# Splitting the first layer of a mixture of experts between ScalarE and VectorE, with a new order of all steps

## The chip, the cores and the metric

The kernel runs on the eight cores of one Trainium2 chip, each core on four of the 32 batch elements, with no exchange between them. The metric is the device time in microseconds of the slowest core. Profiles are of one execution and show its slowest core.

## What is computed

Each batch element is 256 tokens of 128 features. It goes through a gated recurrent attention (part A) and a layer norm; then through a causal attention with 16 heads of 8 (part B) with residual and layer norms; and last through eight experts of which each token uses two (part M). All eight experts are computed for all tokens and weighted by gates, most of which are zero:

```python
nx2 = _layernorm(x, ln2_w, ln2_b)
for e in range(N_EXPERTS):                      # 8
    h = gelu(nx2 @ fc1_w[e].T + fc1_b[e])       # 512 hidden features, exact gelu
    y = h @ fc2_w[e].T + fc2_b[e]
    moe_out = moe_out + y * dense_gates[..., e:e + 1]
out = _layernorm(x1 + x + moe_out)
```

## The kernel before

A core keeps four batch elements in flight, A0 to A3, B0 to B3 and M0 to M3 being their three parts. The order of all work is written out by hand in one string, `SCHEDULE`. A token such as `M1.up7` is a step of part M of element 1, unit 7. Each engine walks the same string and issues, in that order, its own share of each step; steps without a share on an engine are passed over. So the string sets, for each engine, an in-order queue; semaphores hold the engines together. If an instruction at the head of an engine's queue waits, all behind it wait.

Part A: `proj`, `gf`, `gp` (projections, the gates' tanh, exp and ln), `y`, `yt`, `kty`, `ht`, `ok` (chunked states), `softmax`, `qet`, `r`, `ov`, `og`, `ot`, `pr`, `x1`. Part B: `x1c`, `nht` (layer norm), `pqk`, `sc` 0 to 11 (scores in PSUM, whose row maxima VectorE takes by a reduction, L1111; with the last of them it writes the maxima in three parts, L1115 to L1121), `mt` (TensorE transposes these parts, and a DMA puts them where the scores need them), `s` 0 to 11 (scores once more, exponential on ScalarE, L1326), `av`, `tr`, `at`, `pr2`, `nh2` (second layer norm, its transpose), `lg`, `gate` (eight small steps on VectorE), `gt`. Part M: `up` 0 to 15, `b2`, `down` 0 to 15, `end0`, `end1`.

A unit of `up` is half of an expert's 512 hidden features: unit u belongs to expert u // 2. TensorE makes two products of 128 by 128 by 256 in f32, each of them two passes, into one PSUM bank, bank 7 for even units and bank 6 for odd ones, and signals `s_f1_ps`. ScalarE drains the bank by two gelus of 256 columns, each with its column of the bias, into `hx` (L1366 to L1370) and signals `s_h_raw`; TensorE waits for the drain of unit u - 2 before it fills the bank again (L843). `down` uses the same two banks for the second layer, so it begins after all sixteen units (`b2`, L853); VectorE multiplies its result by the gate and adds it to `acc` (L1200). In the first 160 us no unit runs, since A0 to A3 and B0 come first; then M0's and M1's units lie among steps of A3, B1, B2 and B3, and M2's and M3's at the end, with little beside them. `W0.w0` and `W0.w1` are two products whose result nobody uses.

The functions of ScalarE need tables, which are loaded ahead of the first function of another set (ACT_TABLE_LOAD). GpSimd takes small roots and masks. SyncE issues the DMAs. One helper issues every matmul, at L508.

Of the kernel before, what the change touches and what calls it, by code (L numbers as in the profile page):

```python
# [33 lines left out]
ALU = mybir.AluOpType  # L34
# [6 lines left out]
H, DK, M = 8, 16, 64  # L41
# [24 lines left out]
A0.proj A1.proj A0.gf A0.kt A0.pt0 A1.gf A0.gp A1.kt A1.pt0 A1.gp A0.y0 A0.y1 A0.pt1 A1.y0 A1.y1 A1.pt1 A0.dv A0.yt0  # L66
A0.yt1 A0.kty0 A1.dv A1.yt0 A0.kty1 A0.kty2 A1.yt1 A0.ht0 A0.ht1 A1.kty0 A1.kty1 A1.kty2 A0.ht2 A1.ht0 A1.ht1 A0.ok0
A1.ht2 A0.ok1 A1.ok0 A1.ok1 A0.softmax0 A0.softmax1 A0.qet0 A0.qet1 A0.r0 A0.r1 A1.softmax0 A0.ov0 A0.ov1 A1.softmax1
A1.qet0 A0.og A0.ot A0.pr A0.x1 A2.proj A1.qet1 A2.gf A2.kt B0.x1c W0.w0 W0.w1 A2.pt0 A1.r0 A1.r1 A1.ov0 A2.gp A1.ov1
B0.nht A1.og A2.y0 A2.y1 A2.pt1 B0.pqk A2.dv A1.ot A1.pr A1.x1 A2.yt0 A2.yt1 A2.kty0 A2.kty1 B0.sc0 A2.kty2 B0.sc1  # L70
A2.ht0 A2.ht1 A2.ht2 B0.sc2 B0.sc3 A2.ok0 B0.sc4 B0.sc5 A2.ok1 B0.sc6 B0.sc7 A2.softmax0 B0.sc8 B0.sc9 A2.softmax1
A2.qet0 A2.qet1 B0.sc10 B0.sc11 A2.r0 A2.r1 B0.mt A2.ov0 A2.ov1 A2.og B0.s0 B0.s1 B0.s2 B0.s3 B0.s4 B0.av0 B0.s5 B0.s6
B0.s7 A2.ot B0.s8 B0.av1 A2.pr B0.s9 B0.s10 B0.av2 B0.s11 A2.x1 A3.proj B0.av3 B1.x1c B0.tr0 B0.tr1 B0.at A3.gf A3.kt
B0.pr2 A3.pt0 B0.nh2 M0.up0 A3.gp B1.nht M0.up1 M0.up2 A3.y0 A3.y1 A3.pt1 B0.lg B1.pqk A3.dv A3.yt0 B0.gate A3.yt1
M0.up3 A3.kty0 A3.kty1 A3.kty2 M0.up4 M0.up5 A3.ht0 A3.ht1 M0.up6 B1.sc0 B1.sc1 M0.up7 B1.sc2 A3.ht2 B1.sc3 A3.ok0
B1.sc4 A3.ok1 B1.sc5 B1.sc6 A3.softmax0 A3.softmax1 M0.up8 M0.up9 B1.sc7 B1.sc8 A3.qet0 A3.qet1 M0.up10 B1.sc9 B1.sc10
A3.r0 B1.sc11 A3.r1 B0.gt M0.up11 A3.ov0 B1.mt M0.up12 M0.up13 M0.up14 M0.up15 B1.s0 B1.s1 A3.ov1 A3.og M0.b2 B1.s2
M0.down0 B1.s3 B1.s4 B1.av0 B1.s5 B1.s6 M0.down1 B1.s7 B1.s8 B1.av1 B1.s9 B1.s10 B1.av2 A3.ot B2.x1c B1.s11 M0.down2
# [36 lines left out]
def build(nc, x_tok, x_T, k_proj, k_gates, k_gsa, k_attn, k_masks, bv, bo, fc1, fc1_b, fc2, fc2_b, out):  # L115
    ctx = ExitStack()
    with ctx:
# [239 lines left out]
        s_b2_ps = sem("b2_ps")  # L357
        s_acc_ready = sem("acc_ready")
        s_f1_ps = sem("f1_ps")
        s_h_raw = sem("h_raw")  # L360
        s_y_ps = sem("y_ps")
        s_y_acc = sem("y_acc")
        s_varm_ready = sem("varm_ready")
# [1243 lines left out]
```

## Time and profile before

| | us |
|---|---|
| runs | 370.03, 371.11, 391.29 |
| median | 371.11 |
| the profiled execution | 369.5 |
| span of its slowest core, first to last instruction | 367.3 |
| spans of all eight cores | 363.7 to 367.3 |
| mean granted clock of TensorE, by core | 0.923 to 0.930 |

The span of the profiled execution is 2.2 us shorter than its time; what lies around it is start and end. Rows give times from the span's start. A busy share is that of one engine's instructions. An engine's idle time is put down to whoever released it.

### The profile page before, as it was taken

How to read it: one execution, taken by the hardware profiler on the slowest of the kernel's cores; microseconds unless marked ns; L12 is line 12 of the kernel's file. 1: busy time of each engine (PE TensorE's matmuls, PEld its weight loads, DVE VectorE, ACT ScalarE, POOL GpSimd, SP SyncE). 2: the span in 40 equal slices, each digit the busy share in tenths (PEclk: the TensorE clock that was granted, in tenths of full speed). 3: DMA queues.
4: the chain of work that ended last, by engine and by line, in shares of the span. 5: the costliest groups of instructions: out<-in, count | busy, mean ns of one | idle time of the engine just before them, and what ended most of it. 6: DMA issues, size and time to landing. Idle time of an engine off the chain costs nothing.

```text
span 367.3 us, 6903 instructions; the slowest of 8 cores (363.7 to 367.3 us)
## 1 busy us (share of the span) xinstructions
PE 311.5 (85%) x2808; PEld 243.1 (66%) x2808; DVE 201.3 (55%) x565; ACT 171.4 (47%) x303; POOL 86.0 (23%) x126
## 2 busy tenths in 40 slices
PE   3849997388777798569999998789999999999894
PEld 3515857265664666338757887677879877996694
DVE  0444695343869623547995448789553425442133
ACT  1595221146311136559745742378652678318600
POOL 2839423343432031520120310710000001000000
PEclk9998997588789759969999999999999999999999
DMA  6300000000149000000200002002000000000000
GB/s 168 83 0 2 2 2 4 0 29 2 35 143 355 28 0 17 0 0 21 66 2 4 2 3 78 10 3 83 19 2 4 0 2 14 3 2 15 0 2 14
DMA packets 7835, 11.17 MB, mean 30 GB/s; under 512 B 700, under 2 KB 7036, under 8 KB 7548
## 3 DMA queue, kind: packets, MB, share of 16 engines
q1 hardware_dynamic: 7804, 10.74, 9.7%
q8 instruction: 22, 0.36, 0.4%
q14 instruction: 9, 0.07, 0.1%
HBM read 6.97 MB, written 0.52 MB: 20 GB/s over the span
## 4 chain that ended last, share of the span: by engine, by line
PE 59%; DVE 21%; ACT 14%; issue 2%; POOL 1%; DMA 1%; POOLq 0%; SPq 0%; ACTq 0%; DVEq 0%
PE ps L508 55%; ACT hx L1368 4%; DVE nmax_attn L1111 3%; ACT L1368 2%; DMA k_proj<-in_k_proj 1%; DVE arena L990 1%; DVE arena L991 1%; ACT L1251 1%; DVE arena L986 1%; PE ps L789 1%; DVE arena L979 1%; POOL arena L1464 1%; DVE at_attn L905 1%; DVE arena L998 1%; DVE acc L1200 1%
## 5 line engine op out<-in xcount | busy, mean ns | idle before, releaser
L508 PE MATMUL ps<-arena 64*64 64x64 f32 (+11 forms) x890 | 57.1, 259 | 7.0 <-DVE arena L926 3.3
L508 PE MATMUL ps<-fc2s,hx 128*128 128x128 f32 x512 | 61.2, 276 | 0.2
L508 PEld LDWEIGHTS ps<-fc2s,hx 128*128 128x128 f32 x512 | 59.2, 192 | 1.0 <-DVE acc L1200 0.6
L1368 ACT ACTIVATE hx<-ps,fc1bs 128x256 f32<-128x256 f32 x128 | 53.1, 471 | 13.1 <-PE ps L508 12.4
L508 PEld LDWEIGHTS ps<-arena 64*64 64x64 f32 (+5 forms) x890 | 41.2, 148 | 17.7 <-issue 11.3
L1200 DVE SCALAR_TENSOR_TENSOR acc<-ps,gatesm,acc 128x128 f32<-128x128 f32 x64 | 22.3, 350 | 41.5 <-PE ps L508 41.3
L508 PE MATMUL ps<-nx2T_attn,fc1s 128*128 128x256 f32 x128 | 32.8, 395 | 1.5 <-ACT nx2T_attn L1349 0.7
L508 PE MATMUL ps<-QK_attn 96*128 96x128 bf16 (+3 forms) x192 | 28.9, 257 | 3.3 <-DVE nmax_attn L1111 2.6
L508 PE MATMUL ps<-k_masks 128*128 128x256 bf16 (+1 forms) x96 | 30.8, 321 | 0.0
L1326 ACT ACTIVATE pT_attn<-ps 128x512 f32<-128x512 f32 x36 | 20.3, 597 | 17.3 <-PE ps L508 17.1
L508 PEld LDWEIGHTS ps<-nx2T_attn,fc1s 128*128 128x128 f32 x128 | 23.3, 196 | 6.4 <-ACT hx L1368 2.4
L508 PEld LDWEIGHTS ps<-QK_attn 96*128 96x128 bf16 (+1 forms) x192 | 15.1, 102 | 15.3 <-DVE nmax_attn L1111 8.2
L1111 DVE TENSOR_REDUCE nmax_attn<-ps 128x2 f32<-128x512 f32 (+1 forms) x36 | 23.4, 682 | 1.9 <-PE ps L508 1.7
L1368 ACT ACT_TABLE_LOAD x8 | 10.3, 1283 | 19.5 <-PE ps L508 19.4
L1492 POOL TENSOR_TENSOR rstdm<-mvm,eps 128x2 f32<-128x2 f32 x4 | 0.8, 194 | 71.7 <-DVE mvm L1213 71.7
L508 PE MATMUL ps<-arena,fc1s 128*128 128x256 f32 x64 | 16.0, 392 | 0.8 <-DVE acc L1200 0.4
L508 PE MATMUL ps<-nx2T_odd,fc1s 128*128 128x256 f32 x64 | 15.5, 380 | 1.2 <-ACT hx L1368 1.2
L1276 ACT ACTIVATE arena<-arena 128x512 f32<-128x512 f32 x6 | 3.8, 630 | 26.9 <-DVE arena L991 26.9
L1457 POOL TENSOR_TENSOR arena<-arena 128x512 f32<-128x512 f32 x6 | 7.6, 1270 | 33.7 <-ACT arena L1276 33.7
L1430 POOL TENSOR_TENSOR arena<-arena,k_gates 128x512 f32<-128x512 f32 x12 | 12.2, 1039 | 14.0 <-DVE arena L915 14.0
L508 PEld LDWEIGHTS ps<-arena,fc1s 128*128 128x128 f32 x64 | 10.9, 189 | 5.4 <-ACT hx L1368 2.8
L508 PEld LDWEIGHTS ps<-nx2T_odd,fc1s 128*128 128x128 f32 x64 | 11.5, 190 | 3.0 <-ACT hx L1368 1.6
(328 smaller groups left out, 531.4 us busy)
## 6 DMA issues: line engine op xcount, KB each, us to landing
QK_attn<-pT_attn SPq DMA_DIRECT2D x18, 128.0 KB
fc1s<-in_fc SPq DMA_DIRECT2D x1, 2048.0 KB, 9.6
fc2s<-in_fc SPq DMA_DIRECT2D x1, 2048.0 KB, 13.8
arena<-arena SPq DMA_DIRECT2D x6, 128.0 KB
k_gates<-in_k_gates SPq DMA_DIRECT2D x1, 517.0 KB, 6.8
out_dram<-xo SPq DMA_DIRECT2D x4, 128.0 KB, 1.8
arena<-in_x_T SPq DMA_DIRECT2D x3, 128.0 KB, 2.7
arena<-in_x_tok SPq DMA_DIRECT2D x3, 128.0 KB, 2.1
```

The lines of the kernel that those rows point to most:

```text
L508: return nc.tensor.matmul(o, l, r, start=start, stop=stop, skip_group_check=onto)
L789: last = nc.tensor.transpose(tiles(S.bank[2], g), S.oT2[:, g, t * 128:(t + 1) * 128], ident[:])
L905: last = V.tensor_scalar(o[:, t, :], x[:, t, :], stats[:, t, 0:1], root[:, t:t + 1], ALU.subtract, ALU.mult)
L979: V.tensor_tensor(L.kstate[:, c], L.bank[HT_BANK[c]][:, 0:128].unsqueeze(1).broadcast_to([128, HP, 128]), blockmask[:].unsqueeze(2).broadc ...
L986: V.scalar_tensor_tensor(L.okE[:, t, :], L.bank[1 + t], -0.125, L.E[:, t, :], ALU.mult, ALU.mult)\
L1111: V.tensor_reduce(o, S.bank[u % 2].rearrange("p (h n) -> p h n", h=n), AX_X, ALU.max).then_inc(S.s_s_max, 1)
L1200: V.scalar_tensor_tensor(acc[:, t, :], bank[6 + (u + 1) % 2][:, 0:128], gatesm[:, t, e:e + 1], acc[:, t, :], ALU.mult, ALU.add).then_inc(s ...
L1276: X.activation(L.okE[:, t, :], L.okE[:, t, :], ACT.Exp).then_inc(L.s_exp_ready, 1)
L1326: X.activation(S.pT[:, g % 2, w, :], S.bank[u % 2], ACT.Exp).then_inc(S.s_p_ready, 1)
L1368: last = X.activation(hx[:, e, f, :], bank[6 + (u + 1) % 2][:, k * N:(k + 1) * N], ACT.Gelu, bias=fc1bs[:, e * FC + f:e * FC + f + 1])
L1430: P.tensor_tensor(L.qbd[:, g], L.qk2[:, 0, t * 128:(t + 1) * 128].unsqueeze(1).broadcast_to([128, 4, 128]), headmask[:, 4 * g:4 * g + 4].u ...
L1457: P.tensor_tensor(L.thf[:, t, :], L.okE[:, t, :], L.E[:, t, :], ALU.mult).then_inc(L.s_qe_ready, 1)
```

## The change

The even units of `up` stay as they are: ScalarE adds the bias and takes the gelu, 256 columns at a time. For the odd units VectorE adds the bias column from PSUM into `hx`, in two instructions of 256 columns, and signals `s_h_dve`, upon which TensorE may fill the bank again. A new step, `gelu` e, lets ScalarE take the gelu of both halves at once, 512 columns, from `hx` into `hx`, and signals `s_h_gelu`, for which `down` of that expert waits. ScalarE's instructions for an expert go from four to three, and VectorE gets two. `b2` waits for the last drain of either engine. The whole order is new, also where no unit runs, and `W0.w0` and `W0.w1` aren't called. In the diff, the order is cut to the stretches that matter below.

```diff
 SCHEDULE = """
-A0.proj A1.proj A0.gf A0.kt A0.pt0 A1.gf A0.gp A1.kt A1.pt0 A1.gp A0.y0 A0.y1 A0.pt1 A1.y0 A1.y1 A1.pt1 A0.dv A0.yt0
-A0.yt1 A0.kty0 A1.dv A1.yt0 A0.kty1 A0.kty2 A1.yt1 A0.ht0 A0.ht1 A1.kty0 A1.kty1 A1.kty2 A0.ht2 A1.ht0 A1.ht1 A0.ok0
-A1.ht2 A0.ok1 A1.ok0 A1.ok1 A0.softmax0 A0.softmax1 A0.qet0 A0.qet1 A0.r0 A0.r1 A1.softmax0 A0.ov0 A0.ov1 A1.softmax1
-A1.qet0 A0.og A0.ot A0.pr A0.x1 A2.proj A1.qet1 A2.gf A2.kt B0.x1c W0.w0 W0.w1 A2.pt0 A1.r0 A1.r1 A1.ov0 A2.gp A1.ov1
...
-B0.pr2 A3.pt0 B0.nh2 M0.up0 A3.gp B1.nht M0.up1 M0.up2 A3.y0 A3.y1 A3.pt1 B0.lg B1.pqk A3.dv A3.yt0 B0.gate A3.yt1
-M0.up3 A3.kty0 A3.kty1 A3.kty2 M0.up4 M0.up5 A3.ht0 A3.ht1 M0.up6 B1.sc0 B1.sc1 M0.up7 B1.sc2 A3.ht2 B1.sc3 A3.ok0
-B1.sc4 A3.ok1 B1.sc5 B1.sc6 A3.softmax0 A3.softmax1 M0.up8 M0.up9 B1.sc7 B1.sc8 A3.qet0 A3.qet1 M0.up10 B1.sc9 B1.sc10
-A3.r0 B1.sc11 A3.r1 B0.gt M0.up11 A3.ov0 B1.mt M0.up12 M0.up13 M0.up14 M0.up15 B1.s0 B1.s1 A3.ov1 A3.og M0.b2 B1.s2
...
-M0.down9 M0.down10 M0.down11 B1.nh2 B3.x1c B2.sc0 M0.down12 M0.down13 M0.down14 M0.down15 B2.sc1 B2.sc2 M1.up0 M1.up1
-B3.nht B2.sc3 B1.lg B2.sc4 B2.sc5 M1.up2 M1.up3 B2.sc6 B2.sc7 B3.pqk B2.sc8 M1.up4 B2.sc9 M1.up5 M1.up6 B1.gate
-M0.end0 M1.up7 B2.sc10 M1.up8 B2.sc11 M1.up9 M1.up10 B3.sc0 M1.up11 M1.up12 M0.end1 B2.mt B1.gt M1.up13 B3.sc1 B3.sc2
-M1.up14 M1.up15 B3.sc3 B2.s0 B3.sc4 B2.s1 M1.b2 M1.down0 M1.down1 B2.s2 B3.sc5 B3.sc6 B2.s3 M1.down2 B3.sc7 B3.sc8
...
-M1.down12 B2.pr2 B3.s4 B3.av0 B3.s5 B3.s6 M1.down13 M1.down14 B3.s7 B3.s8 B3.av1 B3.s9 B2.nh2 B3.s10 M1.down15 B2.lg
-B3.av2 B3.s11 M2.up0 M2.up1 B3.av3 M1.end0 M2.up2 M2.up3 B3.tr0 M2.up4 M2.up5 B3.tr1 M2.up6 M2.up7 B3.at B2.gate
-M1.end1 M2.up8 M2.up9 B3.pr2 M2.up10 M2.up11 M2.up12 M2.up13 B3.nh2 M2.up14 M2.up15 B2.gt B3.lg M2.b2 M2.down0
...
-M2.down13 M2.down14 M2.down15 M3.up0 M3.up1 M3.up2 M3.up3 M3.up4 M3.up5 M3.up6 M3.up7 M3.up8 M2.end0 M2.end1 M3.up9
-M3.up10 M3.up11 B3.gate B3.gt M3.up12 M3.up13 M3.up14 M3.up15 M3.b2 M3.down0 M3.down1 M3.down2 M3.down3 M3.down4
...
+A0.proj A1.proj A0.gf A1.gf A0.kt A0.pt0 A0.gp A1.kt A1.pt0 A1.gp A0.y0 A0.y1 A0.pt1 A1.y0 A1.y1 A0.dv A0.yt0 A0.yt1
+A0.kty0 A0.kty1 A1.pt1 A0.kty2 A0.ht0 A0.ht1 A1.dv A0.ht2 A0.ok0 A0.ok1 A1.yt0 A0.softmax0 A1.yt1 A1.kty0 A1.kty1
+A1.kty2 A1.ht0 A0.softmax1 A0.qet0 A0.qet1 A1.ht1 A1.ht2 A0.r0 A0.r1 A1.ok0 A1.ok1 A1.softmax0 A1.softmax1 A0.ov0
+A0.ov1 A0.og A0.ot A0.pr A1.qet0 A1.qet1 A0.x1 A2.proj A2.gf A2.kt B0.x1c A1.r0 A1.r1 A2.pt0 A1.ov0 B0.nht A2.gp
+A1.ov1 A1.og A2.y0 A2.y1 A2.pt1 B0.pqk A2.dv A1.ot A2.yt0 A1.pr A2.yt1 A1.x1 A2.kty0 B0.sc0 B0.sc1 A2.kty1 B0.sc2
...
+A3.kt B0.pr2 A3.pt0 B0.nh2 B1.nht M0.up0 A3.gp M0.up1 M0.up2 M0.gelu0 B0.lg A3.y0 A3.y1 A3.pt1 B1.pqk M0.up3 A3.dv
+A3.yt0 B0.gate A3.yt1 M0.up4 M0.gelu1 A3.kty0 A3.kty1 M0.up5 A3.kty2 A3.ht0 M0.up6 M0.gelu2 A3.ht1 M0.up7 A3.ht2
+B1.sc0 B1.sc1 A3.ok0 A3.ok1 B1.sc2 B1.sc3 A3.softmax0 A3.softmax1 M0.up8 M0.gelu3 M0.up9 B1.sc4 A3.qet0 B1.sc5 M0.up10
+M0.gelu4 M0.up11 B1.sc6 B1.sc7 M0.up12 B1.sc8 B1.sc9 A3.qet1 B1.sc10 B0.gt B1.sc11 A3.r0 A3.r1 M0.gelu5 M0.up13 B1.mt
+M0.up14 M0.gelu6 A3.ov0 M0.up15 M0.gelu7 B1.s0 A3.ov1 B1.s1 M0.b2 M0.down0 M0.down1 B1.s2 M0.down2 A3.og B2.x1c B1.s3
...
+M0.down5 B1.tr1 B2.pqk M0.down6 M0.down7 B1.at B1.pr2 M0.down8 A3.pr M0.down9 M0.down10 B1.nh2 M0.down11 A3.x1 B2.sc0
+B2.sc1 M0.down12 B3.x1c B2.sc2 M0.down13 M0.down14 B2.sc3 B2.sc4 M0.down15 B2.sc5 M1.up0 B3.nht B2.sc6 B1.lg M1.up1
+B2.sc7 B2.sc8 M1.up2 M1.gelu0 M1.up3 B3.pqk M1.up4 M1.gelu1 M1.up5 B2.sc9 B2.sc10 M1.up6 M1.gelu2 M1.up7 B1.gate
+M1.up8 M1.gelu3 M1.up9 B2.sc11 M1.up10 M1.gelu4 M1.up11 M1.up12 M1.gelu5 B1.gt B3.sc0 B3.sc1 B2.mt M1.up13 M0.end0
+B3.sc2 M1.up14 B3.sc3 M1.gelu6 M1.up15 B2.s0 M0.end1 B2.s1 B3.sc4 M1.gelu7 B3.sc5 M1.b2 M1.down0 B2.s2 B3.sc6 M1.down1
+M1.down2 M1.down3 B2.s3 M1.down4 B3.sc7 B3.sc8 B2.s4 B2.av0 B2.s5 B2.s6 B3.sc9 B3.sc10 B2.s7 B2.s8 B2.av1 B2.s9 B2.s10
...
+M1.down14 M1.down15 B2.lg M1.end0 M1.end1 B3.av2 B3.s11 M2.up0 M2.up1 B3.av3 M2.up2 M2.gelu0 B3.tr0 M2.up3 M2.up4
+M2.gelu1 B3.tr1 M2.up5 B3.at M2.up6 M2.gelu2 M2.up7 B3.pr2 M2.up8 M2.gelu3 M2.up9 M2.up10 M2.gelu4 M2.up11 M2.up12
+M2.gelu5 B3.nh2 B2.gate M2.up13 M2.up14 M2.gelu6 B2.gt M2.up15 B3.lg M2.gelu7 M2.b2 M2.down0 M2.down1 M2.down2
+M2.down3 M2.down4 M2.down5 M2.down6 M2.down7 M2.down8 M2.down9 M2.down10 M2.down11 M2.down12 M2.down13 M2.down14
+M2.down15 M3.up0 B3.gate M3.up1 M3.up2 M3.gelu0 M3.up3 M3.up4 M3.gelu1 M3.up5 B3.gt M3.up6 M3.gelu2 M3.up7 M3.up8
+M2.end0 M3.gelu3 M3.up9 M3.up10 M3.gelu4 M3.up11 M3.up12 M2.end1 M3.gelu5 M3.up13 M3.up14 M3.gelu6 M3.up15 M3.gelu7
+M3.b2 M3.down0 M3.down1 M3.down2 M3.down3 M3.down4 M3.down5 M3.down6 M3.down7 M3.down8 M3.down9 M3.down10 M3.down11
...
 """
...
-        s_h_raw = sem("h_raw")
+        s_h_act = sem("h_act")
+        s_h_dve = sem("h_dve")
+        s_h_gelu = sem("h_gelu")
         s_y_ps = sem("y_ps")
         s_y_acc = sem("y_acc")
         s_varm_ready = sem("varm_ready")
...
 
             return i * per + k
 
+        def h_read(m, u):
+
+
+            return (s_h_dve if u % 2 else s_h_act), nth(m, NE, u // 2 + 1)
+
         def first(i):
 
             return isinstance(i, int) and i == 0
...
                         pe.wait_ge(s_y_acc, nth(m - 1, NU, NU))
                     pe.wait_ge(s_nx2t_ready, nth(m))
                 elif u >= 2:
-                    pe.wait_ge(s_h_raw, nth(m, NU, u - 1))
+                    pe.wait_ge(*h_read(m, u - 2))
                 for k in range(2):
                     f = 2 * pair + k
                     last = mm(bank[6 + (u + 1) % 2][:, k * N:(k + 1) * N], fc1s[:, e, f * 128:(f + 1) * 128], kept[m].nx2T)
...
 
                 S = attn[m]
                 pe.wait_ge(s_gt_ready, nth(m))
-                pe.wait_ge(s_h_raw, nth(m, NU, NU))
+                pe.wait_ge(*h_read(m, NU - 2))
+                pe.wait_ge(*h_read(m, NU - 1))
                 for t in range(T):
                     last = mm(tiles(bank[6], t), kept[m].gT[:, t, :], fc2bs[:])
                 last.then_inc(s_b2_ps, 1)
...
 
                 e, t = divmod(u, T)
                 if t == 0:
-                    pe.wait_ge(s_h_raw, nth(m, NU, 2 * e + 2))
+                    pe.wait_ge(s_h_gelu, nth(m, NE, e + 1))
                 if u >= 2:
                     pe.wait_ge(s_y_acc, nth(m, NU, u - 1))
                 elif u == 1:
...
                 V.tensor_copy(gatesm[:], kept[m].gates[:, :, 0:NE])
                 V.tensor_tensor(acc[:], kept[m].x12[:], by_tile(bank[6][:, 0:N]), ALU.add).then_inc(s_acc_ready, 1)
 
+            def up(m, u):
+
+
+                e, pair = divmod(u, 2)
+                if not pair:
+                    return
+                dve.wait_ge(s_f1_ps, nth(m, NU, u + 1))
+                if u == 1 and not first(m):
+                    dve.wait_ge(s_y_ps, nth(m - 1, NU, NU))
+                for k in range(2):
+                    f = 2 * pair + k
+                    last = V.tensor_scalar(hx[:, e, f, :], bank[6 + (u + 1) % 2][:, k * N:(k + 1) * N],
+                                           fc1bs[:, e * FC + f:e * FC + f + 1], None, ALU.add)
+                last.then_inc(s_h_dve, 1)
+
             def down(m, u):
 
                 e, t = divmod(u, T)
...
                 ("A", "og"): og_, ("A", "ot"): ot, ("A", "pr"): pr, ("A", "x1"): x1_,
                 ("B", "x1c"): x1c_, ("B", "nht"): nht, ("B", "pqk"): pqk, ("B", "sc"): sc, ("B", "tr"): tr,
                 ("B", "pr2"): pr2, ("B", "nh2"): nh2, ("B", "lg"): lgs, ("B", "gate"): gate, ("B", "gt"): gt,
-                ("M", "b2"): b2, ("M", "down"): down, ("M", "end0"): end, ("M", "end1"): centre_m})
+                ("M", "b2"): b2, ("M", "up"): up, ("M", "down"): down, ("M", "end0"): end, ("M", "end1"): centre_m})
 
         @block.scalar
         def _(act):
...
             def up(m, u):
 
                 e, pair = divmod(u, 2)
+                if pair:
+                    return
                 if u == 0 and first(m):
                     act.wait_ge(s_expert_consts_in, 16 * N_EXPERT_CONSTS)
                 act.wait_ge(s_f1_ps, nth(m, NU, u + 1))
...
                     f = 2 * pair + k
                     last = X.activation(hx[:, e, f, :], bank[6 + (u + 1) % 2][:, k * N:(k + 1) * N], ACT.Gelu,
                                         bias=fc1bs[:, e * FC + f:e * FC + f + 1])
-                last.then_inc(s_h_raw, 1)
+                last.then_inc(s_h_act, 1)
+
+            def gelu(m, e):
+
+                act.wait_ge(*h_read(m, 2 * e + 1))
+                X.activation(hx[:, e, 2:4, :].rearrange("p f n -> p (f n)"), hx[:, e, 2:4, :].rearrange("p f n -> p (f n)"), ACT.Gelu)\
+                    .then_inc(s_h_gelu, 1)
 
             in_order({
                 ("A", "proj"): proj, ("A", "gf"): gf, ("A", "gp"): gp, ("A", "dv"): dv_, ("A", "yt"): yt,
                 ("A", "softmax"): softmax, ("A", "qet"): qet, ("A", "ot"): ot,
                 ("B", "nht"): nht, ("B", "pqk"): pqk, ("B", "mt"): mt, ("B", "s"): exps, ("B", "av"): av, ("B", "at"): at_, ("B", "nh2"): nh2,
-                ("B", "lg"): lgs, ("M", "up"): up})
+                ("B", "lg"): lgs, ("M", "up"): up, ("M", "gelu"): gelu})
 
         @block.gpsimd
         def _(pool):
```

## Rows read from the trace of the kernel before

**Rows 1.** The page: busy time of three engines; the chain by engine.

```profile
PE 311.5 (85%) x2808; PEld 243.1 (66%) x2808; DVE 201.3 (55%) x565; ACT 171.4 (47%) x303; POOL 86.0 (23%) x126
...
PE 59%; DVE 21%; ACT 14%; issue 2%; POOL 1%; DMA 1%; POOLq 0%; SPq 0%; ACTq 0%; DVEq 0%
```

**Rows 2.** Busy time by stretch: us, then TensorE, its loads, VectorE, ScalarE, GpSimd.

```profile
167.17:197.69 30.52, 29.74 (x328) 22.34 (x327) 27.90 (x71) 20.73 (x39) 4.77 (x8) 1.00 0.09 27
...
231.88:255.77 23.89, 21.26 (x141) 17.84 (x140) 19.89 (x63) 15.76 (x32) 8.88 (x10) 1.00 0.12 34
...
297.70:314.29 16.59, 15.75 (x94) 12.80 (x87) 6.72 (x30) 14.55 (x36) 0.98 (x2) 1.00 0.03 8
...
329.71:347.15 17.44, 16.04 (x66) 11.23 (x67) 3.62 (x17) 14.34 (x33) 0.89 (x2) 1.00 0.03 8
```

**Rows 3.** The chain of waits in M3: start, us, what.

```profile
330.88 0.85 ACT hx L1368 x2
...
331.77 1.15 PE ps L508 x4
...
332.94 0.85 ACT hx L1368 x2
```

**Rows 4.** Timeline of M3: start, us, engine; in brackets the idle time before.

```profile
331.77 1.59 PEld L508 LDWEIGHTS ps<-arena,fc1s 128*128 128x128 f32 x8 [0.47 <-ACT hx L1368]
...
332.94 1.70 ACT L1368 ACTIVATE hx<-ps,fc1bs 128x256 f32<-128x256 f32 x4 [0.36 <-PE ps L508]
```

**Rows 5.** ScalarE's groups by line: xcount, busy us, mean ns, idle before.

```profile
L1368 ACT ACT_TABLE_LOAD x8 | 10.3, 1283 | 19.5 <-PE ps L508 19.4
...
L1276 ACT ACTIVATE arena<-arena 128x512 f32<-128x512 f32 x6 | 3.8, 630 | 26.9 <-DVE arena L991 26.9
```

**Rows 6.** Timeline of VectorE: two additions of a column bias in B2.pqk.

```profile
222.00 0.48 DVE L1085 TENSOR_SCALAR qkf_attn<-ps,k_attn 128x256 f32<-128x256 f32 x1
...
222.40 0.47 DVE L1086 TENSOR_SCALAR qkf_attn<-ps,k_attn 128x256 f32<-128x256 f32 x1
```

**Rows 7.** Timeline of VectorE in M0's stretch.

```profile
167.17 1.29 DVE L953 SCALAR_TENSOR_TENSOR arena<-arena 128x512 f32<-128x512 f32 x2 [7.20 <-ACT arena L1258]
...
197.51 0.18 DVE L1118 CAST mparts_attn<-mpb_attn 128x32 f32<-128x32 bf16 x1
...
198.21 0.41 DVE L1181 COPY gT_attn<-ps 128x256 f32<-128x256 f32 x1
```

**Rows 8.** Timeline of VectorE in M1's stretch.

```profile
230.81 0.28 DVE L1065 COPY arena<-x 128x256 f32<-128x256 f32 x1
...
231.88 0.68 DVE L1111 TENSOR_REDUCE nmax_attn<-ps 128x4 f32<-128x512 f32 x1
...
252.07 0.48 DVE L1209 BATCH_NORM_STATS2 bnm<-acc 128x6 f32<-128x128 f32 x2
...
252.81 1.25 DVE L1111 TENSOR_REDUCE nmax_attn<-ps 128x2 f32<-128x512 f32 x2
...
255.59 0.18 DVE L1118 CAST mparts_attn<-mpb_attn 128x32 f32<-128x32 bf16 x1
```

**Rows 9.** Timeline of VectorE in M2's stretch.

```profile
303.73 0.16 DVE L1168 TENSOR_SCALAR gd_attn<-gd_attn 128x2 f32<-128x2 f32 x1
...
305.79 0.60 DVE L905 TENSOR_SCALAR xo<-acc,mvm,rstdm 128x128 f32<-128x128 f32 x2
...
307.46 0.43 DVE L1136 TENSOR_TENSOR arena<-ps,boB 128x256 f32<-128x256 f32 x1 [1.08 <-PE ps L508]
...
309.13 0.39 DVE L1145 TENSOR_TENSOR arena<-arena 128x256 f32<-128x256 f32 x1
...
310.38 0.60 DVE L905 TENSOR_SCALAR arena<-arena 128x128 f32<-128x128 f32 x2 [0.86 <-POOL arena L1477]
```

**Rows 10.** Timeline of VectorE before A0.og.

```profile
64.06 0.42 DVE L1015 SCALAR_TENSOR_TENSOR arena<-arena,ps 128x256 f32<-128x256 f32 x1 [3.55 <-PE ps L508]
```

**Rows 11.** TensorE's weight loads in M1's stretch: total us, times, longest.

```profile
PEld ps L508 <- ACT hx L1368: 1.6, 1, 1.6
```

## What the change will do

> **What bounds the kernel now.** I read the busy shares first. TensorE's matmuls stand at 85% of the span, VectorE at 55%, ScalarE at 47% [rows 1]: no engine is full over the whole, so what counts is who is waited for in each stretch. The chain of waits that ended last says that 59% of the span is TensorE, 21% VectorE and 14% ScalarE, so ScalarE, which the change relieves, holds the smallest share of the three.
>
> Next, the stretches in which first-layer units (M.up) run [rows 2]. They are of two kinds. In the last two, 297.7 to 314.3 (M2) and 329.7 to 347.2 (M3), little but units runs: ScalarE is busy for 14.55 of 16.59 and 14.34 of 17.44 us, VectorE for 6.72 and 3.62. In the other two (M0 between 167 and 198, M1 between 232 and 256) the units lie among the attention of other batch elements, and there VectorE is the fullest after TensorE: 27.90 of 30.52 us and 19.89 of 23.89 us, idle for 2.62 and 4.00.
>
> In M3 the chain of waits shows a loop [rows 3]: four matmul passes take 1.15 us, then ScalarE's two gelus 0.85 us, then the next four passes, so that a period is 332.94 - 330.88 = 2.06 us. It is the loop of one bank: bank 7 is filled, waits 0.02 us, is drained, waits 0.04 us, and is filled again. Bank 6 makes the same loop behind it. TensorE loads weights for 1.59 of the 2.06 us and then stands for 0.47 us until ScalarE has drained bank 7, and ScalarE drains for 1.70 and waits 0.36 us [rows 4]. Neither engine is full; the two banks are.
>
> On this the Trainium skill has a rule: page Perfetto Trace Analysis, section Optimization Strategy, says that a gap which repeats on the engine that should be full can mean that there is no room for the next tile. The repeated 0.47 us is such a gap and the trace agrees. By the rule a second engine that drains doesn't help, as no third bank is added.
>
> **The change part by part.** *The drain of the odd unit, in M3 and M2.* ScalarE gives up two gelus (0.85 us a pair [rows 3]); VectorE takes two additions of a column bias, 256 columns each, from PSUM. The same instruction stands in the attention: two in a row take 0.40 + 0.47 = 0.87 us [rows 6]. Bank 6's loop becomes 1.15 + 0.02 + 0.87 + 0.04 = 2.08 us, bank 7's stays 2.06. So a stretch of eight experts gains nothing: 0 us. The cover for the odd bank is gone only if VectorE comes late.
>
> *The gelu of 512 columns.* The nearest row is the exponential of 512 columns from and to SBUF, 0.63 us [rows 5]. In each period ScalarE has 2.06 - 0.85 = 1.21 us between two even drains, and the order puts gelu(e) behind up(2e+2), so it fits: 0 us. It waits for VectorE's addition, and behind it on ScalarE stand the next even drain and, at the end of M0, the exponentials of B1; TensorE's down(2e) waits for it, but down starts only when all sixteen units are drained. ScalarE's work falls by 32 x (0.85 - 0.63) = 7.0 us in all, VectorE's grows by 32 x 0.87 = 27.8 us (201.3 to 229).
>
> *Table loads.* Following ScalarE's functions through the old order (tanh, abs and exp in one set, ln in a second, gelu in a third) gives the 23 loads of the trace, eight of them before gelus [rows 5]. The new order gives 25: M1.gelu7 now lies between B2.s1 and B2.s2 and costs two more, 2.57 us, in a stretch where ScalarE is free half of the time and TensorE has M1.down to do. Cost 0, up to 2.6 us if B2.s2 is then late; in M3 the first load goes, but it was hidden behind the first fill, so 0.
>
> *VectorE's queue in M0.* B1 goes on when VectorE has written the last part of its row maxima (start 197.51), 30.3 us after it began y0 of A3 (167.17) [rows 7], and for 27.90 of the 30.52 us up to the end of that it worked. The new order puts up1, up3, up5, up7, up9 and up11 ahead of that point, 6 x 0.87 = 5.2 us, and gT's copy, 0.41 [rows 7]: 5.6 us more. Idle time can take between nothing and all of 2.62 us; I take half, since some gaps are waits between dependent steps: +4.3 us (3.0 to 5.6). Against it TensorE has filled up12 and up13 by then instead of after it, 2 x 0.80 = 1.6 us, while part of A3.ov moves behind; I take back 1.0 (0 to 2.0). Net +3.3 us, from +1.0 to +5.6.
>
> *VectorE's queue in M1.* The same path runs from B2's first reduction (231.88) to its last part (255.59) [rows 8], with 4.00 us idle. The order puts up1 to up9 into it (5 x 0.87 = 4.35), B3.x1c, which stood ahead of it (1.07, from 230.81 to 231.88), and takes M0.end0 out (0.74, from 252.07 to 252.81) [rows 8]: +4.7 us; half of the idle absorbs 2.0. Net +2.7 us, from +0.7 to +4.7. What ScalarE gives back here is one wait of TensorE for a gelu, 1.6 us [rows 11]; it stands in a stretch paced by VectorE, so I count it in the lower bound of the sum only.
>
> *VectorE's queue in M2.* Between two odd drains VectorE has 2.06 - 0.87 = 1.19 us. B3.tr's two short steps fit. B3.pr2 takes from 307.46 to 309.13, 1.67 us: 0.5 too much. B3.nh2 (0.39 and 0.60) and B2.gate (303.73 to 305.79, 2.06) [rows 9] now stand together between the drains of up11 and up13: 3.05 us, 1.9 too much. In the old trace the same steps cost nothing, since only ScalarE drained. TensorE has the transposes and one even fill to do meanwhile: +2.4 us, from +0.6 to +3.5 (if lg is late too).
>
> *M3.* B3.gate comes ahead of up1, whose fill ends some 1.95 us after the stretch begins (1.15 and half of 1.59, [rows 3, 4]); the gate (2.06, [rows 9]) ends at about 2.1: +0.2 us, from -0.5 to +1.0. M2.end0 and end1 fit between drains.
>
> *The order of the first 160 us* has no unit in it. A0 now runs ahead of A1, and two warm-up matmuls go. The most it can give is the 3.55 us that VectorE waits before A0.og [rows 10]; but A1's two ok steps and softmax now stand on VectorE ahead of og, about as much, so I take -0.5 us, from -3.5 to +2.0.
>
> **The sum.** 0 + 0 + 0 + 3.3 + 2.7 + 2.4 + 0.2 - 0.5 = +8.1 us. The profiled execution took 369.5 us (span 367.3 and 2.2 around it), 1.6 below the median of 371.1, so 369.5 + 8.1 = 377.6 us. The ends: +1.0 + 0.7 + 0.6 - 0.5 - 3.5 - 1.6 = -3.3 us, and 5.6 + 4.7 + 3.5 + 1.0 + 2.0 + 2.6 = +19.4 us.
>
> **Rivals.**
> *TensorE's own pace (faster).* If two engines that drain let the banks alternate at the pace of the weight loads, a period falls from 2.06 to 1.6 us: 8 x 0.46 = 3.7 us in each of M2 and M3, 7.4 together; with the 1.6 us of M1 and half of VectorE's costs (-4.2) the sum is 369.5 - 7.4 - 1.6 + 4.2 = 364.7, and with VectorE's costs hidden 360.5. For it: ScalarE is the busiest drain there [rows 2]. Against it: the loop of a bank holds one fill and one drain in turn whoever drains [rows 3]. It decides if even drains begin less than 2.0 us apart. The Trainium skill, page Perfetto Trace Analysis, section Identifying the Most-Contended Engine, ranks engines by occupancy and would work on the fullest first. By it ScalarE, at 82% of M3 against 64% for weight loads, would be what to relieve; the loop in the trace speaks against it. Chance 0.20.
>
> *VectorE has room (no change).* The idle 2.62 and 4.00 us take all but little of the drains, TensorE fills its gaps with units moved forward, and M2's steps lie beside fills: 369 to 373 us. For it: in M1 idle and added time are nearly equal. Against it: M0, where they are not. Chance 0.17.
>
> *VectorE's queue holds all the others up (much slower).* It runs in order, so an addition whose fill is late also holds back the reductions behind it, whose banks TensorE waits for; then idle time absorbs nothing, and the upper ends come together: 369.5 + 5.6 + 4.7 + 3.5 + 1.0 = 384.3 us, more if the front loses. It decides where VectorE is idle, waiting for fills, between reductions of M0 and M1. Chance 0.13.
>
> **How the numbers follow.** The forecast's own case (371 to 383 us) has 0.50. A measurement of this kernel tells about 2% from no change: 363.7 and 378.5 us. Faster: 0.17, nearly all from the first rival. Slower: 0.22 of the forecast's own (its upper part) and 0.13 of the last, 0.35. Within 2%: the rest, 0.48. The range, 363 to 385, leaves out the lower part of the first rival and the tail of the last.
>
> **What would show it.** Right: a period of 2.06 to 2.1 us in M3 as before; VectorE near 229 us; 25 table loads; in M0 and M1 VectorE idle for less than 5% and the waits of TensorE for VectorE's reductions longer; M2's units over some 19 us instead of 16.6. Wrong: a period of 1.6 us in M3, or B1's and B2's last row-maximum parts as early as before. What would overthrow the sum without any of its steps is the front: there the new order can win or lose some microseconds that I can't read from the old trace.

## The result and the profile after

The changed kernel takes 383.88 us (median of 4 runs, 382.8 to 384.64) against 371.45 before: a ratio of 1.0353, 95% interval 1.0313 to 1.0394. It is slower, by 12.4 us where I forecast 6.5 over the median. The profiled execution took 382.8 us with a span of 380.6, so the spans differ by 13.3 us. (In some executions one die's granted clock was low throughout: the medians below count these executions too, the ratios and their intervals leave them out, the stages of e4 and e11 are read on undisturbed cores, and the medians of e6 and e11 are not used.)

The page of the changed kernel, first busy time by engine, then the chain by engine, then two groups (line, operation, xcount | busy us, mean ns | idle before):

```profile
PE 320.1 (84%) x2804; PEld 245.9 (65%) x2804; DVE 228.0 (60%) x629; ACT 165.4 (43%) x273; POOL 85.7 (23%) x126
...
PE 56%; DVE 32%; ACT 4%; issue 3%; DMA 2%; POOL 1%; SPq 0%; POOLq 0%; DVEq 0%
...
L1213 DVE TENSOR_SCALAR hx<-ps,fc1bs 128x256 f32<-128x256 f32 x64 | 27.9, 478 | 20.7 <-PE ps L517 20.4
...
L1402 ACT ACTIVATE hx<-hx 128x512 f32<-128x512 f32 x32 | 20.1, 628 | 3.2 <-DVE hx L1213 3.1
```

Beside [rows 1]: the work moved as computed, VectorE 228.0 us (forecast 229), a gelu of 512 columns 628 ns (0.63), 25 table loads (25). A share of the chain is a share of the span: on it ScalarE fell from 14% of 367.3 us to 4% of 380.6, 36 us less, and VectorE rose from 21% to 32%, 45 us more. TensorE's matmuls are busy for 8.6 us longer with the same passes but for W0's four: the mean granted clock is 0.911 on this core and was 0.930 on the one profiled before.

To place the time I cut every trace at four marks: ScalarE's nx2T copy of B0 (M0's units need it), that of B1, and the first pass of M1's, M2's and M3's b2. "Front" is the time of the first mark, M0 lies between the two copies, M1 from there to its b2, M2 and M3 between the b2s; 20.2 us follow in every kernel. Without the front they repeat on all eight cores within 0.2 us in the two kernels. The front differs by core (155.2 to 158.9 us before), so its median over the eight is shown too.

| kernel | front, profiled core (median) | M0 | M1 | M2 | M3 |
|---|---|---|---|---|---|
| before | 158.9 (156.9) | 72.5 | 30.0 | 52.9 | 32.9 |
| after | 163.9 (163.4) | 73.3 | 34.8 | 55.0 | 33.3 |
| difference | +5.0 (+6.5) | +0.8 | +4.8 | +2.2 | +0.5 |
| forecast | -0.5 | +3.3 | +2.7 | +2.4 | +0.2 |

The five add up to 13.3 us, the difference of the spans. M0 and M1 exchange work: M0.down11 and A3.x1 stand behind the copy of B1 now. Together they cost 5.6 us, forecast 6.0; taken singly, both lie outside the ranges that I gave (+1.0 to +5.6, +0.7 to +4.7).

Busy time by stretch, the columns as in [rows 2], with granted clock, DMA share and GB/s behind GpSimd's; first the kernel before (up to A0.og; then M0 and M1, each cut at ScalarE's mT copy behind the last row-maximum part):

```profile
0.00:64.06 64.06, 47.71 (x467) 33.74 (x468) 34.25 (x62) 26.39 (x33) 30.89 (x48) 0.94 0.16 37
...
158.91:198.22 39.31, 37.82 (x348) 27.41 (x349) 29.49 (x75) 26.67 (x46) 4.77 (x8) 0.92 0.07 21
198.22:231.42 33.20, 30.20 (x308) 25.50 (x307) 17.53 (x62) 15.72 (x30) 5.80 (x8) 1.00 0.08 26
231.42:257.00 25.58, 22.95 (x154) 19.35 (x152) 21.54 (x69) 17.42 (x35) 8.88 (x10) 1.00 0.11 32
```

and the changed one, the same stretches and M2's and M3's units:

```profile
0.00:69.07 69.07, 52.48 (x466) 34.51 (x466) 34.75 (x62) 26.27 (x33) 30.16 (x48) 0.88 0.14 34
...
163.91:205.49 41.58, 37.73 (x316) 27.71 (x317) 33.89 (x85) 26.41 (x42) 5.00 (x8) 0.93 0.07 20
205.49:237.22 31.73, 28.81 (x330) 24.48 (x329) 18.17 (x60) 14.23 (x26) 5.77 (x8) 1.00 0.09 27
237.22:267.49 30.27, 26.76 (x166) 21.61 (x165) 26.21 (x78) 15.85 (x30) 7.92 (x8) 0.94 0.09 27
...
308.10:327.10 19.00, 16.62 (x94) 12.65 (x87) 12.89 (x44) 13.06 (x28) 0.89 (x2) 1.00 0.03 7
...
342.67:360.43 17.76, 16.59 (x67) 11.23 (x67) 10.32 (x33) 10.44 (x24) 0.89 (x2) 1.00 0.02 7
```

Up to A0.og TensorE stands idle as long as before (64.06 - 47.71 = 16.4 us, then 16.6), but the same passes take 4.8 us more, at a clock of 0.88 instead of 0.94. VectorE, whose idle time I had counted on in M1, is idle for 4.0 us there as before (25.58 - 21.54, 30.27 - 26.21): nothing of it was used up.

### The profile page after: what moved, and what is told of

It reads as the page before. It is cut to its first block, busy times and chain, and to the rows that moved or that the text cites. A ratio compares the mean times of both kernels' runs of the same rounds, so it can differ in the third digit from the quotient of the medians.

```text
span 380.6 us, 6932 instructions; the slowest of 8 cores (377.8 to 380.6 us)
## 1 busy us (share of the span) xinstructions
PE 320.1 (84%) x2804; PEld 245.9 (65%) x2804; DVE 228.0 (60%) x629; ACT 165.4 (43%) x273; POOL 85.7 (23%) x126
## 4 chain that ended last, share of the span: by engine, by line
PE 56%; DVE 32%; ACT 4%; issue 3%; DMA 2%; POOL 1%; SPq 0%; POOLq 0%; DVEq 0%
PE ps L517 52%; DVE nmax_attn L1121 3%; DVE hx L1213 2%; DMA hx<-in_x_T 2%; DVE arena L1001 1%; DVE qkf_attn L1106 1%; DVE arena L989 1%; DVE arena L1000 1%; ACT hx L1395 1%; DVE arena L996 1%; DVE acc L1225 1%; DVE arena L936 1%; PE ps L798 1%; POOL arena L1497 1%; DVE arena L947 1%
## 5 line engine op out<-in xcount | busy, mean ns | idle before, releaser
L517 PEld LDWEIGHTS ps<-arena 64*64 64x64 f32 (+5 forms) x890 | 40.3, 140 | 17.1 <-issue 11.0
L1225 DVE SCALAR_TENSOR_TENSOR acc<-ps,gatesm,acc 128x128 f32<-128x128 f32 x64 | 22.1, 349 | 35.7 <-PE ps L517 35.3
L1395 ACT ACTIVATE hx<-ps,fc1bs 128x256 f32<-128x256 f32 x64 | 26.8, 470 | 34.4 <-PE ps L517 34.3
L1213 DVE TENSOR_SCALAR hx<-ps,fc1bs 128x256 f32<-128x256 f32 x64 | 27.9, 478 | 20.7 <-PE ps L517 20.4
L517 PE MATMUL ps<-QK_attn 96*128 96x128 bf16 (+3 forms) x192 | 29.8, 262 | 3.9 <-DVE nmax_attn L1121 3.6
L1402 ACT ACTIVATE hx<-hx 128x512 f32<-128x512 f32 x32 | 20.1, 628 | 3.2 <-DVE hx L1213 3.1
L517 PE MATMUL ps<-nx2T_odd,fc1s 128*128 128x256 f32 x64 | 17.4, 409 | 1.9 <-ACT hx L1395 1.2
```

The source lines that it names most:

```text
L517: return nc.tensor.matmul(o, l, r, start=start, stop=stop, skip_group_check=onto)
L1213: last = V.tensor_scalar(hx[:, e, f, :], bank[6 + (u + 1) % 2][:, k * N:(k + 1) * N], fc1bs[:, e * FC + f:e * FC + f + 1], None, ALU.add)
L1225: V.scalar_tensor_tensor(acc[:, t, :], bank[6 + (u + 1) % 2][:, 0:128], gatesm[:, t, e:e + 1], acc[:, t, :], ALU.mult, ALU.add).then_inc(s ...
L1395: last = X.activation(hx[:, e, f, :], bank[6 + (u + 1) % 2][:, k * N:(k + 1) * N], ACT.Gelu, bias=fc1bs[:, e * FC + f:e * FC + f + 1])
L1402: X.activation(hx[:, e, 2:4, :].rearrange("p f n -> p (f n)"), hx[:, e, 2:4, :].rearrange("p f n -> p (f n)"), ACT.Gelu)\
```

## The experiments

**The front.** e1 is the changed kernel with the old order up to B0.nh2.

```diff
-A0.proj A1.proj A0.gf A1.gf A0.kt A0.pt0 A0.gp A1.kt A1.pt0 A1.gp A0.y0 A0.y1 A0.pt1 A1.y0 A1.y1 A0.dv A0.yt0 A0.yt1
...
+A0.proj A1.proj A0.gf A0.kt A0.pt0 A1.gf A0.gp A1.kt A1.pt0 A1.gp A0.y0 A0.y1 A0.pt1 A1.y0 A1.y1 A1.pt1 A0.dv A0.yt0
...
```

> The changed kernel with the order of the kernel before up to B0.nh2 (the first 160 us, no unit in it) and the new order from there on. Theory: the trace of the changed kernel has B0's second transposed norm 5.0 us later than before, so the front is 5.0 of the 13.3 us; with the old front the time falls by about 5 us, to 378.9, and B0's norm lies near 159 again. Rival: the two profiles show different cores and different arrivals of the first loads, and the loss is all in VectorE's added work: no change, 383.9.

Measured: 378.26 us, ratio 1.0202 (1.0156 to 1.0248), 5.6 us below the changed kernel. Front 157.2 us (median over the cores), M0 to M3 as changed on six cores: 73.3, 34.8, 55.0, 33.3 (on the other two M0 and M1 are shorter, as told below). So the front costs some 5.6 us, and the rest of the change some 7.

e2 puts back only one of the front's moves.

```diff
-A0.proj A1.proj A0.gf A1.gf A0.kt A0.pt0 A0.gp
+A0.proj A1.proj A0.gf A0.kt A0.pt0 A1.gf A0.gp
```

> The changed kernel with one token moved: A1.gf stands behind A0.pt0 again, where it was before. Theory: 3.3 of the front's 5.0 us are there by A0.pt1 (36.28 against 33.01), since A0.kt and A0.pt0 wait behind A1.gf on TensorE, A0.gp's matmuls then run at half the clock (3.29 against 1.95 us) and all follows: 380.6. Rival: the front is lost because A1's ok and softmax stand ahead of A0.og, and the early delay is absorbed there: 383 to 384.

Measured: 381.8 us, ratio 1.0282 (1.0233 to 1.0331), by the ratios 2.6 us below the changed kernel, nearer to the theory's 3.3 than to its rival's 0 to 1. A0.pt1 begins at 32.0 us again (median over the cores; 34.6 changed, 32.1 before), A0.og at 65.8 (68.5 and 63.1). Half of the loss at A0.og goes with A1.gf. TensorE's timeline shows how, before:

```profile
21.42 1.95 PE L508 MATMUL ps<-arena,k_gsa 128*128 128x512 f32 x4 [1.72 <-DVE arena L947]
```

and after:

```profile
14.88 2.33 PE L517 MATMUL ps<-k_gates,fc2s 128*128 128x128 f32 x8
17.05 0.38 PE L555 MATMUL ps<-k_gates,arena 128*128 128x128 f32 x2
18.88 1.08 PE L517 MATMUL ps<-arena 128*64 128x256 f32 x8 [1.45 <-DVE arena L936]
22.45 3.29 PE L517 MATMUL ps<-arena,k_gsa 128*128 128x512 f32 x4 [2.48 <-DVE arena L957]
```

A1.gf (14.88) stands ahead of A0.kt (17.05). A0.gp comes a microsecond later, and its four passes take 3.29 us instead of 1.95. TensorE had waited 2.48 us instead of 1.72 ahead of them, and the granted clock from 20 to 24 us is 0.87 instead of 1.00.

e14 makes that one move in the kernel before.

```diff
-A0.proj A1.proj A0.gf A0.kt A0.pt0 A1.gf A0.gp
+A0.proj A1.proj A0.gf A1.gf A0.kt A0.pt0 A0.gp
```

> The kernel before with one step moved: A1.gf goes ahead of A0.kt and A0.pt0, as in the changed kernel. If that alone makes A0's chain late, A0.pt1 comes 2.5 us later (34.6 instead of 32.1, median over the cores) and the run takes 371 + 2.5 = 373.5 us. If it costs only together with the rest of the new order, 371 us.

Measured: 372.22 us against 370.03, ratio 1.0061 (1.0037 to 1.0086); A0.pt1 at 33.9, A0.og at 65.2, the first mark at 160.2 us (156.9 before). The move costs by itself, between 1.4 and 3.2 us by the interval.

e13 adds to e2 that A1's ok and softmax steps go behind A0.pr.

```diff
-A1.ok0 A1.ok1 A1.softmax0 A1.softmax1 A0.ov0 A0.ov1 A0.og A0.ot A0.pr A1.qet0
+A0.ov0 A0.ov1 A0.og A0.ot A0.pr A1.ok0 A1.ok1 A1.softmax0 A1.softmax1 A1.qet0
```

> The changed kernel with A1.gf put back behind A0.pt0, and besides A1's two ok steps and its two softmax steps moved from ahead of A0.ov to behind A0.pr. If these steps on VectorE are the other half of what the front lost, A0.og comes 2.5 us earlier than with A1.gf alone put back (median over the cores 65.8), at 63.2 us, and the run takes 381.8 - 3 = 379 us. If A1 has to pay for it later on, A0.og comes earlier and B0's nx2T doesn't: 381.8 us.

Measured: 389.78 us, ratio 1.0489 (1.0425 to 1.0553). A0.og comes at 63.0 us (median), 2.8 earlier than in e2 and as early as before. But the first mark comes at 169.3 us, 8.4 later than in e2, and the time misses both expectations by 8 us or more; that A1, now late, holds up what follows is argued from the order, not shown. VectorE's timeline of the changed kernel shows the steps ahead of A0.og that e13 moved:

```profile
62.67 0.69 DVE L996 SCALAR_TENSOR_TENSOR hx<-ps,hx 128x512 f32<-128x512 f32 x1 [0.45 <-PE ps L517]
...
67.29 1.46 DVE L1008 TENSOR_REDUCE fc2s<-hx 128x8 f32<-128x512 f32 x2
...
69.07 0.42 DVE L1025 SCALAR_TENSOR_TENSOR arena<-arena,ps 128x256 f32<-128x256 f32 x1
```

The wait of 3.55 us of [rows 10] is gone, filled by A1's steps, and A0.og begins 5 us later.

Yet these steps need not cost anything at A0.og. In e2 the cores run the same order at different clocks. On core 3 A0.og begins at 63.17 us, as early as before, with A1's steps still ahead of it; on core 1 it begins at 66.00 us. The stretch up to A0.og, on core 3 and then on core 1 (columns as above):

```profile
0.00:63.17 63.17, 48.09 (x466) 33.66 (x466) 34.65 (x62) 26.39 (x33) 30.08 (x48) 0.93 0.16 37
...
0.00:66.00 66.00, 50.78 (x466) 34.95 (x466) 34.77 (x62) 26.40 (x33) 30.07 (x48) 0.88 0.14 36
```

The same 466 passes are busy for 2.7 us longer at the lower clock, and A0.og is 2.8 us later. On the other six cores of e2 they are busy for 49.7 to 50.9 us, and A0.og begins at 64.8 to 66.9. So the other half of the loss goes with the clock at which these passes run. e14 shows the same of A1.gf: on the two of its cores whose passes are busy for 47.6 and 47.8 us, as before, A0.og begins at 64.5 and 63.9 us, on the other six, with 48.4 to 49.8 us, at 64.7 to 66.6. In the changed kernel no core has less than 49.5 us (46.9 to 47.7 before). TensorE's idle time up to that mark is 15 to 17 us on every core of all four kernels. Behind A0.og the changed front is some 1 us longer than before (median over the cores), so the two missing W0 products, which stood behind it, can have cost no more than that.

**Order and engines apart.** e4 has the new order, but ScalarE drains every unit with gelus of 256 columns; e3 has the old order with VectorE's additions, gelu(e) behind up(2e+2).

In both the whole order is exchanged; the same place of it, in e4 against the kernel before:

```diff
-A3.pt0 B0.nh2 M0.up0 A3.gp B1.nht M0.up1 M0.up2 A3.y0
+A3.pt0 B0.nh2 B1.nht M0.up0 A3.gp M0.up1 M0.up2 B0.lg A3.y0
...
```

and in e3 against the changed one:

```diff
-A3.pt0 B0.nh2 B1.nht M0.up0 A3.gp M0.up1 M0.up2 M0.gelu0 B0.lg A3.y0
+A3.pt0 B0.nh2 M0.up0 A3.gp B1.nht M0.up1 M0.up2 M0.gelu0 A3.y0
...
```

> The new order without the change of engines: ScalarE drains every unit by two gelus, as before. Theory: +5.0 us of the front, and M2 and M3 as before (16.6 and 17.4 us, since VectorE drains nothing), M0 and M1 within 1 us: 376.5. Rival: the order is harmless and VectorE's drains are the loss: 371 to 372.

> The change of engines without the new order: the order of the kernel before, with each gelu put behind the next even unit. Theory: no loss in the front; VectorE's queue costs some 2 us in M0, 2.5 in M1, 2 in M2 and 1.7 in M3, where B2.gate, B3.gate and end0/end1 lie between odd drains: 379. Rivals: VectorE's 27.8 us of added work are the whole loss and a worse order makes it worse still: 384 or more; or VectorE has room and the new order alone is the loss: 371 to 373.

Measured: e4 384.71 us, ratio 1.0366 (1.0319 to 1.0412); e3 390.25, ratio 1.0536 (1.0476 to 1.0597). Both expectations missed. Stages of e4 (four undisturbed cores): M0 74.7 to 77.0, M1 34.3 to 35.7, M2 53.9, M3 32.9; the front lasts 161.5 to 164.7 us. Of e3, on most cores: M0 76.0, M1 35.4, M2 56.7, M3 39.0 to 39.6, and on the slowest 76.2, 38.2, 58.2 and 39.3. So the order alone costs as much as the whole change, 1.0 us of it in M2. In the old order the change of engines costs 19 us, in the new one nothing (383.88 against 384.71): the new order pays 13 us to make room for additions that then win none of it back. The largest miss of e3 is M3, 6.1 us or more for 1.7: on its chain M2.end0 and end1 with GpSimd's root, and then the whole of B3.gate, lie between two additions.

**M0 and M1.** e12 and e6 are the changed kernel with ScalarE alone draining in M0, or in M1.

```diff
-                if pair:
+                if pair and m in SPLIT:
                     return
```

SPLIT is (1, 2, 3) in e12, (0, 2, 3) in e6, and VectorE's up and ScalarE's gelu leave out the same M.

> The changed kernel with M0 alone drained by ScalarE (gelus of 256 columns there, no bias on VectorE); all else as changed. If VectorE's additions hold B1's row maxima back by 3.3 us, it takes 380.6 us. If the new order does it and the additions are covered, it stays at 384 us; if ScalarE is by now the engine that is late in M0, 387 us.

> The changed kernel, with M1 alone drained by ScalarE as before (no bias on VectorE there, gelus of 256 columns); the order and M0, M2 and M3 stay as changed. If VectorE's additions are what makes M1 4.6 us longer, it comes out 4 to 5 us under the changed kernel: 379 us. If the new order of the steps in M1 does it, whoever drains, it stays at 384 us, with M1 at 34 to 35 us from nx2T to the bias of the second layer.

Measured: e12 386.31 us, ratio 1.0428 (1.0392 to 1.0465), M0 74.7 to 77.1 us where the changed kernel has 73.3. The additions don't cost 3.3 us in M0, they save: 1.4 us against the one core of e12 whose mean clock in M0 is that of the changed kernel (0.96), 2.5 to 3.8 against the others, at 0.93 to 0.95. In time it is less, as M1 is 33.3 us long on seven of e12's cores and 34.8 in the changed kernel. e6: profiled execution 383.1 us, no faster than the changed kernel, M1 34.3 us long, as its rival said. The chains of waits (start, us, what) show what I had not read in M0. Before:

```profile
161.75 1.28 ACT L1368
...
163.90 1.28 ACT L1257
...
167.61 1.28 ACT L1368
...
170.49 1.28 ACT L1356
...
174.61 1.28 ACT L1368
```

After:

```profile
173.31 0.87 DVE arena L963 x2
...
179.06 0.79 DVE hx L1213 x2
...
192.11 1.21 DVE arena L1001
193.34 0.63 ACT arena L1301
193.99 1.28 ACT L1395
```

and e12:

```profile
174.19 1.28 ACT L1408
...
182.31 1.28 ACT L1302
...
183.84 5.38 PE ps L528 x20
```

Up to 176 us M0 was ScalarE's: five table loads (6.4 us) and gelus in a row, with VectorE the fullest by share but not the one waited for. With VectorE's additions the chain leaves ScalarE and runs over VectorE from 172 to 193 us; without them, in e12, ScalarE holds it until 183.8. (From 177 to 189 the chain of the kernel before runs over TensorE and VectorE, then over ScalarE until 192.) In M1 of e6 TensorE's loads wait longer for ScalarE's gelus than in [rows 11] (total us, times, longest), which pays for VectorE's relief:

```profile
PEld ps L528 <- ACT hx L1408: 4.4, 4, 2.0
```

e9 and e10 use that both orders have done the same steps at B0.nh2, B1.s0 and B2.lg. Their front is the old one and their tail, from B2.lg on, the changed one; e9 is as changed in M1 and as before in M0, e10 the other way.

In e9 SPLIT is (1, 2, 3), in e10 (0, 2, 3). The seams against the kernel before, of e9:

```diff
-M0.up15 B1.s0 B1.s1 A3.ov1 A3.og M0.b2
+M0.up15 B1.s0 A3.ov1 B1.s1 M0.b2
...
```

and of e10:

```diff
-B0.nh2 M0.up0 A3.gp B1.nht M0.up1 M0.up2 A3.y0
+B0.nh2 B1.nht M0.up0 A3.gp M0.up1 M0.up2 M0.gelu0 B0.lg A3.y0
...
-M0.up15 B1.s0 B1.s1 A3.ov1
+M0.up15 M0.gelu7 B1.s0 B1.s1 A3.ov1
```

> The kernel before up to the first exponential of B1 (M0 in the old order, ScalarE alone draining it), and the changed kernel from there: new order and split in M1, M2 and M3. With the old M0 and the new M1, M2 and M3. If the loss of the middle belongs to M1 as its stage lengths say (5 us), it takes 374.6 + 4 = 378.5 us, no less than the run with the old front. If the new M0 causes it and hands steps on, it takes 374.6 us, as the run with the tail alone.

> The complement: old front, the new order and split in M0 (from B0's second layer norm to the first exponential of B1), the old order with ScalarE alone in M1, and the changed kernel from B2's logits on. If M0's piece costs what I predicted, 374.6 + 3.3 = 377.9 us; if M1's piece is what costs, 375 us. Should VectorE's additions be paid back by ScalarE's relief, below 374 us.

Measured: e9 377.09 us, ratio 1.0167 (1.0124 to 1.021); e10 377.35, ratio 1.0184 (1.0139 to 1.0228). M0 and M1 together last 102.5 us before and 108.1 changed; in e9 104.6 to 104.8 on six cores and 107.8 on the two whose clock fell in M1 (0.91), in e10 104.4 to 106.0. Either piece costs 2 to 3.5 us. The rest is the clock. In M1 of the changed kernel three stretches of 2.5 us show it (columns as above):

```profile
244.70:247.20 2.50, 0.88 (x5) 0.46 (x5) 2.18 (x3) 1.25 (x3) 2.44 (x2) 1.00 0.00 0
247.20:249.70 2.50, 2.50 (x14) 1.93 (x13) 1.82 (x12) 1.85 (x2) 2.38 (x2) 0.70 0.00 0
249.70:252.20 2.50, 2.50 (x11) 2.02 (x10) 2.07 (x4) 1.49 (x2) 0.16 (x1) 0.62 0.00 0
```

TensorE is idle for 1.6 us, and the clock falls to its lower level for a while. What that costs is read in e1, whose cores run the same steps from B0.nh2 on. M1 on its core 0 and on its core 3:

```profile
231.81:266.65 34.84, 31.23 (x196) 24.97 (x197) 30.75 (x91) 18.80 (x34) 8.81 (x10) 0.95 0.08 25
...
230.81:264.12 33.31, 29.80 (x199) 23.92 (x197) 30.58 (x91) 18.82 (x34) 8.81 (x10) 1.00 0.09 26
```

So the lower clock costs 1.5 us in M1; the changed kernel has 34.8 us on all eight cores. In M0 it is 0.9 (73.3 against 72.4). On the two cores of e1 that keep the clock M0 and M1 together last 105.7 us: of the 5.6 us, 3.2 go with the order and the additions, 2.4 with the clock.

What the additions do in M1 depends on it too. Up to the mT copy M1 takes 28.75 us in e9 at a clock of 1.00 and 29.65 in e6: 0.9 us saved. But e6's M1 lasts 34.25 us on all its cores, with the mean clock at 0.95 on six and 1.00 on two, so where ScalarE drains alone the lower clock costs nothing. The changed kernel's M1, with the clock down, lasts 34.84 us: there the additions lose 0.6.

**The tail.** e5 is the old kernel up to B2.lg and the changed one from there, SPLIT = (2, 3).

```diff
-B2.lg B3.av2 B3.s11 M2.up0 M2.up1 B3.av3 M1.end0 M2.up2
+B2.lg M1.end0 M1.end1 B3.av2 B3.s11 M2.up0 M2.up1 B3.av3 M2.up2 M2.gelu0
...
```

> The kernel before up to the logits of B2 (so M0 and M1 drained by ScalarE alone, in the old order), and from there on the changed kernel's order with VectorE's bias and the gelu of 512 columns, in M2 and M3 alone. By my prediction the stretch M2 costs 2.4 us and M3 0.2: 371.4 + 2.6 = 374.0 us, a period of 2.06 us in M3. By the rival that the costs all come from the attention's stretches, and the tail is free: 371.4 us. By the rival of TensorE's own pace: 364 us and a period of 1.6 us.

Measured: 374.58 us, ratio 1.01 (1.0023 to 1.0178); M2 55.2, M3 33.3. By the stages M2 and M3 cost 2.8 us, forecast 2.6; the time alone says no more than 1 to 7.

e11 moves B2's gate out from between two additions.

```diff
-B3.nh2 B2.gate M2.up13
+B3.nh2 M2.up13
-M2.up0 M2.up1
+M2.up0 B2.gate M2.up1
```

> The changed kernel with one step moved: B2's gate goes from between VectorE's additions of up11 and up13 to behind up0 of M2. By my prediction B3's nh2 and this gate together cost 1.9 us of M2 there and nothing in a place of its own: M2 1.9 us shorter, 382.0 us. By the rival that M2 waits for ScalarE's gelus or the loop of the banks and not for these steps, M2 stays 55.0 us long and the time 383.9.

M2 takes 55.9 us on the four undisturbed cores: 0.9 longer, not 1.9 shorter. The chain of the changed kernel has the wait that I had forecast:

```profile
320.28 0.88 DVE hx L1213 x2
321.16 0.33 DVE arena L1155
321.49 0.52 DVE arena L915 x2
...
324.07 0.80 DVE hx L1213 x2
...
324.91 1.15 PE ps L517 x4
```

After the addition of up11 nh2 and the gate take 2.9 us, then up13's addition runs and TensorE fills up15. In e11 the chain has the same gate at its new place:

```profile
309.10 0.03 DVE gates_attn L1184
...
309.53 0.89 DVE hx L1213 x2
...
310.46 1.99 PE ps L517 x8
```

The addition of up1 is late and TensorE waits 1.2 us for it. From the first gelu to up11's addition e11 takes 1.4 us more (13.6 against 12.1), and from there to b2 0.6 less (6.2 against 6.8). Neither place is free.

**Two banks.** e7 is the kernel before, ScalarE alone draining, with four PSUM banks in M2 and M3; e8 is e5 with the same; DEEP is (2, 3), and up_depth(m) is 4 in those two stages and 2 elsewhere. In M2 the first use of the two new banks also waits for B2's last exponentials.

```diff
+        def up_bank(m, u):
+            if m in DEEP:
+                return bank[(7, 6, 3, 4)[u % 4]]
+            return bank[6 + (u + 1) % 2]
...
-                elif u >= 2:
-                    pe.wait_ge(s_h_raw, nth(m, NU, u - 1))
+                elif u >= up_depth(m):
+                    pe.wait_ge(*h_read(m, u - up_depth(m)))
```

> The kernel before, in its order, with ScalarE alone draining, but M2 and M3 go round four PSUM banks (7, 6, 3, 4) instead of two. If the loop of one bank (1.15 + 0.02 + 0.85 + 0.04 us) holds the pace, the period falls from 2.06 us to ScalarE's own 1.70, so 8 x 0.36 = 2.9 us less in each of M2 and M3, less the filling at the start: 366 us. If ScalarE or TensorE sets the pace, the period stays 2.06 and the time 371.4 us.

> The kernel of the old order up to B2's logits, VectorE's bias and the gelu of 512 columns in M2 and M3 alone, and four PSUM banks in M2 and M3. If a third and fourth bank are what the split lacked, neither drain nor bank holds and the period goes to TensorE's 1.60 us or below, and the 2.4 us of VectorE's steps in M2 hide behind the two banks more: 371.4 - 2 x 3.7 = 364 us, 2 us under the four banks without the split. If VectorE's steps still hold M2 up, 367 us; if banks don't matter, 374 us as with the tail alone.

Measured: e7 367.1 us, ratio 0.9911 (0.9883 to 0.994), the fastest of all; e8 368.98, ratio 0.9942 (0.9908 to 0.9976). M3 is 30.7 us in e7 and 30.9 in e8 (32.9 before), M2 52.3 and 53.5. ScalarE's even drains in M3, in the changed kernel:

```profile
347.95 0.84 ACT L1395 ACTIVATE hx<-ps,fc1bs 128x256 f32<-128x256 f32 x2 [0.70 <-PE ps L517]
...
350.01 0.84 ACT L1395 ACTIVATE hx<-ps,fc1bs 128x256 f32<-128x256 f32 x2 [0.70 <-PE ps L517]
```

and in e8:

```profile
339.29 0.84 ACT L1408 ACTIVATE hx<-ps,fc1bs 128x256 f32<-128x256 f32 x2 [0.37 <-PE ps L528]
...
341.01 0.84 ACT L1408 ACTIVATE hx<-ps,fc1bs 128x256 f32<-128x256 f32 x2 [0.37 <-PE ps L528]
```

With two banks the period is 2.06 us with or without the split [rows 3]; with four it is 1.72. In e7 TensorE runs 48 passes in one piece of the timeline, 10.63 us, 1.77 a period:

```profile
330.42 10.63 PE L527 MATMUL ps<-arena,fc1s 128*128 128x256 f32 x48 [0.44 <-DVE acc L1237]
```

The banks were the limit in M3, with one draining engine and with two. With four banks TensorE's passes set the pace in e8, where ScalarE waits 0.37 us for each even unit: 1.72 us, not the 1.6 I had read from its weight loads. In e7 ScalarE's 24 gelus beside these 48 passes stand in one piece of 10.34 us too, so there the two engines are about level, and ScalarE alone keeps up; the split then only adds VectorE's steps to M2 (53.5 against 52.3).

## Why the prediction was wrong

The step that failed is *the order of the first 160 us*: "so I take -0.5 us, from -3.5 to +2.0". It costs 5.0 us between the profiled cores and 5.6 by e1, outside that range. That the front could overthrow the sum I had said, and yet set it at nearly nothing. I had seen that A1's two ok steps and softmax go ahead of A0.og and let them fill the wait of 3.55 us; they do, and A0.og is still 5 us later. What I left out is A1.gf ahead of A0.kt on TensorE, with which half of the loss at A0.og goes (e2, e14), and TensorE's clock, which no term of the sum has: with the new order the same passes take 4.8 us more up to A0.og, and on the three cores of e2 and e14 on which they take at most 0.8 us more than the 47.3 us of before (median), A0.og is 0.1 to 1.4 us late. With the front at the 5.0 us of the profiled cores the sum would have been 8.1 + 0.5 + 5.0 = 13.6 us for a measured 13.3, but that the other terms add up is luck in part.

*VectorE's queue in M0 and in M1* came out at 5.6 us together for 6.0 by luck, as the reason is another. The additions save 1.4 us or more in M0 (e12), and in M1 they save 0.9 at the full clock (e6 and e9) and lose 0.6 at the changed kernel's. What costs is the order: 2 to 3.5 us with either piece alone (e9, e10), more where ScalarE drains (e4), and 2.4 us of lower clock in the two (e1). I had taken the engine with the highest share in the stretch for the one that paces it; in the first 15 us of M0 the chain had ScalarE there. That VectorE would be idle for less than 5% was wrong too (4.06 of 30.27 us in M1). *M2* (+2.2 for +2.4) is half luck: 1.0 of it stands in e4 too, where VectorE adds nothing, so VectorE's queue, with the wait at the place named, is left with some 1.2; that the gate costs nothing elsewhere is wrong (e11). *M3* (+0.5 for +0.2) holds. *The odd drain* in M3 gains nothing, as forecast: the period is 2.06 us. *Gelu* and *table loads* hold.

Of the rivals, *TensorE's own pace* fell with the period. *VectorE's queue holds all the others up* named 384.3 us, and the time is 383.9; its mechanism isn't what happened, since its 5.6 us in M0 are 0.8, and the front it left open is the largest term. *VectorE has room* was right of M0's additions, and of M1's at the full clock, and blind to the price of the order.

The Trainium skill, page Perfetto Trace Analysis, section Optimization Strategy, says that a gap which repeats on the engine that should be full can mean too few buffers; e7 agrees, 2.06 us a period falling to 1.77 with two more banks and no second engine.

Open: how the order's cost in M0 and M1 falls on its single moves, and why the new order lowers the clock in the front, and more on some cores than on others.

## What to carry to other kernels

Before a second engine is put on a drain, count the buffers: here two more banks gave some 3 us (2.7 by the stages, 3.3 by the ratio) where the second engine gave none. The engine with the highest share in a stretch needn't pace it; read the chain within that stretch. A new order is a change of its own, to be priced step by step and tested alone, best by swapping pieces at the points where both orders have done the same steps.

## What the runs showed of the hardware

TensorE's granted clock differs between cores that run the same steps, and its price depends on who paces the stretch. M1 takes 34.8 us at a mean clock of 0.95 and 33.3 at 1.00 where VectorE drains the odd units (e1), and 34.3 at either where ScalarE drains all (e6). The gap of 1.6 us in M1 is there on every core of both: behind it the clock falls on six cores and stays at 1.00 on two, in e1 as in e6.

VectorE's two normalizations of 128x128 elements take 0.59 us at one place of M1 and 2.16 us six microseconds later, while GpSimd fills a buffer. Of the 32 such instructions on that core of the changed kernel five take 1.06 to 2.09 us each, all five beside a GpSimd memset or a two-input instruction of 128x512 elements; the other 27 take 0.33 to 0.35 us, three of them with GpSimd at work too. The changed kernel's timeline of VectorE:

```profile
238.38 0.59 DVE L915 TENSOR_SCALAR x<-arena 128x128 f32<-128x128 f32 x2
...
244.73 2.16 DVE L915 TENSOR_SCALAR arena<-arena 128x128 f32<-128x128 f32 x2
```

and GpSimd's:

```profile
242.49 7.37 POOL L1428 MEMSET arena<- 128x256 f32 x6
```

The kernel before has the same stretch (2.09 us on its chain at 237.17), so it isn't part of the difference. The Trainium skill, page GPSIMD Engine Reference, section Specifications, says that GpSimd's SBUF interfaces are shared with VectorE, and that they contend when a VectorE instruction runs in a 2-port perf mode or has two SBUF inputs. The five slow instructions beside GpSimd's work agree with contention; in which mode they run no run here shows, and none took the memset away.
